# Output projection: residual added by an accumulating DMA instead of VectorE, with the residual copied ahead

## The diff under test

Before the query loop, 64 pairs of DMAs copy the own tokens of `x1h` into `x2h` through the two slabs in SBUF. In the output projection the residual is no longer loaded. ScalarE copies each PSUM result into a slab, and a DMA that adds to what it finds in DRAM (`accum_op=ALU.add`) puts it into `x2h`. These DMAs alternate between two semaphores, and a slab is written again once the DMA of two rounds ago, out of the same slab, is complete. The waits that named VectorE's add now name ScalarE's copy.

```diff
-              "xload0": "gpsimd", "xload1": "gpsimd", "xstore": "gpsimd"}
+              "xload0": "gpsimd", "xload1": "gpsimd", "xstore": "gpsimd",
+              "xsta": "gpsimd", "xstb": "gpsimd"}
...
-    def dma(self, stream, out, in_, waits=()):
+    def dma(self, stream, out, in_, waits=(), accum=False):
         e = STREAM_ENG[stream]
-        return self.emit(e, (lambda q, o=out, i=in_: q.dma_start(out=o, in_=i)),
-                         waits, 16, isem=stream)
+        if accum:
+            fn = lambda q, o=out, i=in_: q.dma_start(out=o, in_=i, accum_op=ALU.add)
+        else:
+            fn = lambda q, o=out, i=in_: q.dma_start(out=o, in_=i)
+        return self.emit(e, fn, waits, 16, isem=stream)
...
+    def store_q():
+        return [(s, pr.cnt[s]) for s in ("xstore", "xsta", "xstb") if pr.cnt[s]]
...
@@ after the K and V projections, before the query loop
+        pc = pr.cnt["xstore"]
+        for i2 in range(64):
+            of, ts2 = i2 // 2, i2 % 2
+            par = i2 % 2
+            w = [("xstore", pc), ("vector", prep_v)] if i2 == 0 else ([("xstore", pr.cnt["xstore"])] if i2 >= 2 else [])
+            gl = pr.dma("xload%d" % par, slabs[par],
+                        x1h_r[:, of, 256 + ts2 * 512:256 + (ts2 + 1) * 512], w)
+            pr.dma("xstore", x2h_r[:, of, ts2 * 512:(ts2 + 1) * 512], slabs[par],
+                   [("xload%d" % par, gl)])
+        precopy_done = pr.cnt["xstore"]
...
@@ output projection, each of 64 rounds per group of 8 heads
-                    xsem = "xload%d" % sli
-                    wld = [("vector", prep_v)] if (hp == 0 and gidx == 0) else []
-                    wld = wld + [("xstore", pr.cnt["xstore"])]
-                    gld = pr.dma(xsem, slabs[sli],
-                                 (x1h_r[:, of, 256 + ts2 * 512:256 + (ts2 + 1) * 512] if hp == 0
-                                  else x2h_r[:, of, ts2 * 512:(ts2 + 1) * 512]), wld)
...
                     if gidx >= 2:
-                        wmm.append(("vector", wo_ev[gidx - 2]))
+                        wmm.append(("scalar", wo_ev[gidx - 2]))
...
-                    ev = pr.emit("vector", lambda v, sli=sli, sl=slot: v.tensor_tensor(
-                        slabs[sli], sl[:, 0:512], slabs[sli], ALU.add),
-                        [("tensor", mmc), (xsem, gld)], 1)
+                    xsem = ["xsta", "xstb"][gidx % 2]
+                    ev = pr.emit("scalar", lambda s, sli=sli, sl=slot: s.activation(
+                        slabs[sli], sl[:, 0:512], ACT.Copy),
+                        [("tensor", mmc), (xsem, pr.cnt[xsem]), ("xstore", precopy_done)], 1)
                     wo_ev[gidx] = ev
-                    pr.dma("xstore", x2h_r[:, of, ts2 * 512:(ts2 + 1) * 512], slabs[sli],
-                           [("vector", ev)])
+                    pr.dma(xsem, x2h_r[:, of, ts2 * 512:(ts2 + 1) * 512], slabs[sli],
+                           [("scalar", ev)], accum=True)
```

More of the change, by code:

```diff
@@ L192, in ln_prep @@
             wld = list(entry) if i == 0 else ([("vector", apply2[i - 2])] if i >= 2 else [])
-            wld = wld + [("xstore", pr.cnt["xstore"])]
+            wld = wld + store_q()
             sem = "xload%d" % par
@@ L554, in feed @@
                         if h % 8 == 0 and h > 0:
-                            w.append(("vector", wo_done))
+                            w.append(("scalar", wo_done))
                         if h == 0:
@@ L690, in attn @@
                     if gidx >= 2:
-                        wmm.append(("vector", wo_ev[gidx - 2]))
+                        wmm.append(("scalar", wo_ev[gidx - 2]))
                     elif hp > 0:
-                        wmm.append(("vector", wo_ev[62 + gidx]))
+                        wmm.append(("scalar", wo_ev[62 + gidx]))
                     mmc = 0
@@ L702, in attn @@
                     womm_last = mmc
-                    ev = pr.emit("vector", lambda v, sli=sli, sl=slot: v.tensor_tensor(
-                        slabs[sli], sl[:, 0:512], slabs[sli], ALU.add),
-                        [("tensor", mmc), (xsem, gld)], 1)
+                    xsem = ["xsta", "xstb"][gidx % 2]
+                    ev = pr.emit("scalar", lambda s, sli=sli, sl=slot: s.activation(
+                        slabs[sli], sl[:, 0:512], ACT.Copy),
+                        [("tensor", mmc), (xsem, pr.cnt[xsem]), ("xstore", precopy_done)], 1)
                     wo_ev[gidx] = ev
-                    pr.dma("xstore", x2h_r[:, of, ts2 * 512:(ts2 + 1) * 512], slabs[sli],
-                           [("vector", ev)])
+                    pr.dma(xsem, x2h_r[:, of, ts2 * 512:(ts2 + 1) * 512], slabs[sli],
+                           [("scalar", ev)], accum=True)
             womm_prev_grp = womm_last
-            wo_done = pr.cnt["vector"]
+            wo_done = pr.cnt["scalar"]
             wo_ev = {62: wo_ev[62], 63: wo_ev[63]} if 63 in wo_ev else wo_ev
@@ L713, in attn @@
                 stage_wq(hp * 8 + 8, extra=[("tensor", womm_last)])
-                feed = make_qfeeder(hp * 8 + 8, extra_first=[("vector", wo_ev[63])])
+                feed = make_qfeeder(hp * 8 + 8, extra_first=[("scalar", wo_ev[63])])
                 feed(64)
@@ L719, in build @@
     ffn(x2h_r, out_r, OWN)
-    total_gps = pr.cnt["xstore"]
+    total_st = {s: pr.cnt[s] for s in ("xstore", "xsta", "xstb")}
     with nc.Block() as block:
@@ L737, in run @@
                 if e == "gpsimd":
-                    eng.wait_ge(sems["xstore"], total_gps)
+                    for s, v in total_st.items():
+                        if v:
+                            eng.wait_ge(sems[s], v)
             return run
```

## The program it belongs to

```python
x = x + 0.5 * ffn(layernorm(x))      # x: (2, 4096, 4096) float32
x = x + attn(layernorm(x))           # 32 query heads of 128, one K and V head
x = x + 0.5 * ffn(layernorm(x))
# attn: Q = x@Wq.T, K, V; rope; sliding windows of 512, sigmoid scores, normalised,
#       neighbouring windows blended; return out.reshape(B, S, HD) @ Wo.T
```

## Where the time went without the edit

| | |
|---|---|
| two timed runs | 5747.46 and 5908.42 us, median 5827.94 us |
| profiled execution, its own time | 5742.96 us |
| its span, slowest core (6) | 5741.4 us |
| cores | 5717.3 to 5741.4 us, mean TensorE clock 0.744 to 0.754 |
| busy: PE, VectorE, ScalarE, GpSimd | 58%, 20%, 20%, 9% |
| first matmuls of the K and V projections | after 1340 us |
| first store to `x2h`, last one | 1834.2 us, 5003.6 us |

### One profiled run, no edit

The page is one execution under the profiler, slowest core; times in us unless marked ns, Lnnn a source line. Parts: engine busy times, 40 slices in busy tenths (PEclk is TensorE's granted clock), DMA queues, the critical chain, the costliest instruction groups (busy, mean ns, idle before and its releaser), DMA issues.

```text
span 5741.4 us, 40504 instructions; the slowest of 8 cores (5717.3 to 5741.4 us)
## 1 busy us (share of the span) xinstructions
PE 3337.1 (58%) x14547; PEld 1514.0 (26%) x14804; DVE 1171.4 (20%) x1954; ACT 1172.4 (20%) x1401; POOL 525.5 (9%) x900
## 2 busy tenths in 40 slices
PE   2379999534565444655444555444555544326998
PEld 1134444222332111333111233111233211113443
DVE  3611111351222000222000122100122100042111
ACT  3312111231222000222000222100122100042232
POOL 0101111110000111000111000111000011110111
PEclk8689999767786655777566777566787666557999
DMA  4336556332111333110333211233211133333776
GB/s 119 98 88 176 168 170 178 106 103 75 37 37 46 104 109 114 53 44 24 105 108 108 66 44 30 88 106 102 89 41 44 55 104 103 114 103 97 221 216 183
DMA packets 641079, 570.93 MB, mean 99 GB/s; under 512 B 35953, under 2 KB 568690, under 8 KB 640626
## 3 DMA queue, kind: packets, MB, share of 16 engines
q1 hardware_dynamic: 556914, 283.07, 18.1%
q0 software_dynamic: 83968, 285.27, 15.5%
HBM read 459.18 MB, written 109.05 MB: 99 GB/s over the span
## 4 chain that ended last, share of the span: by engine, by line
DMA 38%; PE 33%; DVE 12%; issue 8%; ACT 6%; DVEq 1%; POOL 1%; SPq 0%; POOLq 0%; ACTq 0%
DMA arena<-x2h 14%; PE PS L415 12%; DMA x2h<-arena 10%; PE PS L558 7%; DMA arena<-wqT 5%; DMA arena<-x1h 4%; DVE arena L703 3%; PE PS L628 3%; DMA out<-arena 2%; PE PS L655 2%; ACT arena L256 2%; PE PS L613 2%; DVE arena L635 1%; DVE arena L646 1%; PE PS L659 1%
## 5 line engine op out<-in xcount | busy, mean ns | idle before, releaser
L696 PE MATMUL PS<-arena 128*128 128x512 bf16 x2004 | 870.9, 609 | 993.9 <-DVE arena L703 979.4
L256 ACT ACTIVATE arena<-arena 128x512 bf16<-128x512 f32 (+1 forms) x784 | 582.0, 765 | 2875.8 <-PE PS L696 1689.7
L415 PE MATMUL PS<-arena 128*128 128x512 bf16 x5015 | 1129.9, 380 | 28.2 <-ACT arena L256 20.7
L558 PE MATMUL PS<-arena 128*128 128x512 bf16 x1984 | 537.2, 409 | 316.4 <-ACT arena L608 246.3
L696 PEld LDWEIGHTS PS<-arena 128*128 128x128 bf16 x2048 | 262.2, 137 | 1600.2 <-issue 1591.4
L415 PEld LDWEIGHTS PS<-arena 128*128 128x128 bf16 x5120 | 502.1, 98 | 631.0 <-issue 31.3
L703 DVE TENSOR_TENSOR arena<-PS,arena 128x512 f32<-128x512 f32 x256 | 177.1, 692 | 1743.3 <-DMA arena<-x2h 1293.8
L43 POOL DMA_DIRECT2D x2h<-arena x256 | 140.1, 547 | 2798.2 <-DVE arena L703 2793.6
L558 PEld LDWEIGHTS PS<-arena 128*128 128x128 bf16 x2048 | 205.5, 103 | 555.9 <-issue 374.4
L635 DVE COPY arena<-PS 128x516 f32<-128x516 f32 (+1 forms) x160 | 94.2, 589 | 1153.7 <-PE PS L628 1153.7
L655 PE MATMUL PS<-arena 128*128 128x128 f32 x512 | 133.0, 349 | 231.4 <-DVE arena L650 231.4
(11 more groups left out here) (94 smaller groups left out, 2139.3 us busy)
## 6 DMA issues: line engine op xcount, KB each, us to landing
arena<-wbaseT SPq DMA_DIRECT2D x256, 512.0 KB, 5.8
arena<-wqT SPq DMA_DIRECT2D x256, 256.0 KB, 3.1
arena<-woT SPq DMA_DIRECT2D x256, 256.0 KB, 3.6
x2h<-arena POOLq DMA_DIRECT2D x256, 256.0 KB, 2.3
arena<-x2h POOLq DMA_DIRECT2D x256, 256.0 KB, 3.2
arena<-xin POOLq DMA_DIRECT2D x24, 1024.0 KB, 9.7
arena<-xin POOLq DMA_DIRECT2D x96, 256.0 KB, 3.8
x1h<-arena POOLq DMA_DIRECT2D x96, 256.0 KB, 2.6
```

Source lines behind the costliest of these rows:

```text
L256: c = pr.emit("scalar", lambda s, si=i % 2, d=dst_bf_ap: s.activation(d, wstage[si], ACT.Copy), wc, 1)
L415: pr.emit("tensor", lambda t, c=c, sl=slot, of=of, t0=t0, n=n: t.matmul(sl, wb[of % 2][:, c, :], xlnb[:, c, t0:t0 + n], start=(c == 0), st ...
L558: qmm[h] = pr.emit("tensor", lambda t, c=c, par=h % 2, hf=hf: t.matmul(PS1[:, hf * 512:(hf + 1) * 512], wqb[par][:, c, :], xlnb[:, c, 256 ...
L696: mmc = pr.emit("tensor", lambda t, gg=gg, of=of, ts2=ts2, sl=slot: t.matmul(sl[:, 0:512], wqb[of % 2][:, gg, :], wout8[:, gg, ts2 * 512:( ...
```

## A guess before measuring

The prediction took the slab's store, load and add in series in the output projection to bound the kernel; 5742 - 780 (gain there) + 10 (contention from the copy ahead) gave about 4970 us, range 4700 to 5300 us.

## On the chip

Faster: a run takes 15.9% less time than it did.

| | before | after |
|---|---|---|
| ratio of undisturbed executions | 1 | 0.8414, interval 0.8382 to 0.8446 |
| undisturbed executions | 5740.72 us the fastest | 4832.39 to 4875.46 us |
| median of all executions | 5760.71 us | 4984.73 us |
| profiled execution, its span | 5741.4 us (core 6) | 4850.5 us (core 4) |
| mean TensorE clock, by core | 0.744 to 0.754 | 0.813 to 0.823 |

What follows compares the result with a forecast made beforehand.

Steps and rivals of the forecast that it cites:

- the slab's round trip: Output projection: store, next load, then VectorE's add in series set a round of 7.05 us, not TensorE or bytes.
- The term before: Output projection before the change: 4 x 64 rounds of 7.05 us each, about 1800 us of the span.
- The term after: Output projection after: casts, 16 matmuls, copy and semaphores in series, 8 us a pair of rounds, gaining about 780 us.
- The clock: Output projection: busier TensorE gets the high clock part of the time; fully at 0.27 us a matmul, 6.4 us a pair.
- The accumulating DMA: Output projection's store: may take twice a plain store's 2.8 us and still be hidden, each slab having a pair's time.
- the copy ahead: Before the query loop: 370 us in its own chain, done before the first slab is wanted, costing some 10 us by contention.
- The rival: Output projection: accumulating DMAs need some 15 us each, a round takes 8 us, kernel about 5980 us; chance of slower 0.06.

## Looking back

### Why the prediction was right

**What bound the kernel.** The forecast said that the slab's round trip, store, then load, then VectorE's add, set a round of 7.05 us, not TensorE or bytes. This is the main cause of the outcome, and it is shown from both sides. With load, add and plain store kept, but four slabs and the loads issued two rounds ahead, the kernel took 4755 to 4778 us, ratio 0.8296, while the change itself gave 0.8414. With the change in place but only one accumulating DMA in flight it took 5420 us, against 5761 to 5782 before. So the change is fast because the transfers of two slabs overlap: a slab's DMA has to be complete only two rounds later, and not before the next round's result can be put into the other slab. Taking out the load and the add is one way to that, and worth about 6 of 16 points without the overlap.

**The size of it.** The term before, 256 rounds of 7.05 us, was read from one round; the mean of all is 7.49 us, so 256 x 0.44, about 110 us, was left out. The term after was taken as 8 us a pair of rounds, about halfway between 9.2 us at the low clock and 6.4 us at the query projection's pace; the mean is 7.3 us, 128 x 0.7, about 90 us more. Together the output projections gained 968 us where 780 was said. Both errors go the same way; the forecast is only about 120 us off because 77 us were lost elsewhere where 10 were forecast. That part of its nearness is luck.

**The clock.** That TensorE would be granted more once it waited less was right: 0.62 to 0.87 in this stage, 0.432 to 0.278 us a matmul, 2.5 us less in the 16 matmuls of a pair. It follows from the overlap and adds to it: with one DMA in flight the same 16 matmuls stand in the program, but a round took 5.7 us and the clock rose only to 0.72.

**The accumulating DMA.** The forecast let it take twice a plain store's 2.8 us and still called it hidden, since each slab has a pair's time. The condition held, a median of 5.1 us from issue to landing, but the conclusion did not: a plain store in its place made the kernel 3.0 points faster. A slab's trip also holds ScalarE's copy and the way to the issue, 1.1 us, so with landings of 3.7 to 6.6 us it takes 4.8 to 7.7 us of a pair's 7.3, and ScalarE waited in 25 of 63 rounds. And the load on the DMA engines was not counted: 117.8 us of all 16 in a stage of 227 us, more than load and store together took before (20.1% of 470 us = 94.5 us). That is the DMA's own work and not an effect of crowding: with only one in flight it was 30.6% of 363 us = 111 us, and a landing took 4.5 us. With it the engines were 0.80 busy, and `woT`'s slabs landed in 5.3 us instead of 3.7. Four slabs removed ScalarE's waits and gave only half a point, the intervals touching. So the load on the DMA engines, through late weights and a clock of 0.87 instead of 1.00, fits better than the latency of one DMA; no run changed the load alone, since the plain store shortens the landing too (2.9 us).

**What was given back.** Said: 10 us, in contention with the copy ahead. Measured: 77 us. The first store into `x2h` came at 1851 us instead of 1835 (medians of the 8 cores). That fits contention with the copy, which ran for 435 us where 370 was said and ended with 100 us to spare: from the first query matmul to the first store it took 426 us before and 440 us now, and 424 us in the run with load and add kept and four slabs, which has no copy. The changed kernel itself was not run without the copy. The larger part, 45 us in three places, the forecast lacked. Here is the end of the second output projection in the timeline, before (core 6) and after (core 4):

```profile
3179.56 1.15 ACT L256 ACTIVATE arena<-arena 128x512 bf16<-128x512 f32 x2 [17.10 <-PE PS L696]
...
3191.91 0.55 POOL L43 DMA_DIRECT2D x2h<-arena  x1 [4.70 <-DVE arena L703]
3192.36 1.39 ACT L256 ACTIVATE arena<-arena 128x512 bf16<-128x512 f32 x2 [2.51 <-DMA arena<-wqT]
...
3194.00 15.79 PE L558 MATMUL PS<-arena 128*128 128x512 bf16 x63 [14.54 <-ACT arena L256]
```

```profile
2749.94 1.14 ACT L263 ACTIVATE arena<-arena 128x512 bf16<-128x512 f32 x2
2750.56 0.84 POOL L45 DMA_DIRECT2D x2h<-arena  x1 [1.28 <-ACT arena L263]
2757.28 1.36 ACT L263 ACTIVATE arena<-arena 128x512 bf16<-128x512 f32 x2 [6.20 <-DMA arena<-wqT]
2761.17 1.39 ACT L263 ACTIVATE arena<-arena 128x512 bf16<-128x512 f32 x2 [2.52 <-DMA arena<-wqT]
2765.12 1.40 ACT L263 ACTIVATE arena<-arena 128x512 bf16<-128x512 f32 x2 [2.56 <-DMA arena<-wqT]
2766.66 15.69 PE L576 MATMUL PS<-arena 128*128 128x512 bf16 x64 [18.83 <-ACT arena L263]
```

The next queries' matmuls start 2.1 us after the last store before, and 16.1 us after it now; over all cores and the three places the medians are 2.2 and 15.1 us. From the first of their 8 weight casts to these matmuls it takes 14.4 us before and 16.7 us now, most of it waits for the weights (`wqT`) to land. Before, 6 of the 8 casts ran while the last two slow rounds waited for their slabs; now only the first two come before the last store's issue, and the rest stands in the open: about 13 us, three times. The 15 us after the last store are within what cores differ by (733 us on core 0, 753 us on core 4, in the same execution).

**The rival**, a kernel slower than before, needed 15 us per accumulating DMA; its landings took 3.7 to 7.6 us in the first two projections of core 4.

### What to carry to other kernels

When an engine waits each round for a load that waits for a store, look first for the missing overlap: more slabs, a semaphore for each, and a load issued after the store rather than before it on an in-order queue together gave at least as much here as moving the add into the DMA (ratio 0.8296 against 0.8414, and against 0.8359 where the accumulating DMAs had four slabs too, the intervals of these last two touching). An accumulating DMA saves a load and an engine's work, but its price in DMA engine time has to be put beside what it replaces. And a stage made faster loses the idle time in which the next stage's work used to be done.

### What the runs showed of the hardware

Accumulating 16.4 MB of float32 into DRAM took 117.8 us of 16 DMA engines, 2.8 times the plain store's 41.5 us, in 8984 packets against 4990 on that queue. In the trace's packet records the accumulating DMAs go in packets of 2048 bytes and the plain stores in packets of 4096, and the smaller ones take longer, 234 ns in the mean against 164: twice the packets, each 1.43 times as long, make up the factor. It also cost GpSimd 0.85 us to issue against 0.55. The Trainium skill, page "Collectives: The Full Stack", section "The bandwidth ceiling", says of the add in a ReduceScatter that it needs two source reads and so two read descriptors for each chunk. No run here shows that for these DMAs: their bytes are counted once, 16.4 MB as with the plain store, so the doubled number of packets comes from their halved size, and why a packet of half the size takes longer stays open.

TensorE's granted clock in the same stage, with the same matmuls, was 0.62, 0.72, 0.87 and 1.00 at rounds of 7.5, 5.7, 3.65 and 2.9 us (busy 45%, 49%, 61% and 63% of the stretch): the matmuls themselves became shorter, 0.432 to 0.230 us, as the waits between them went. Less waiting brought shorter matmuls here, so a microsecond of wait taken out was worth more than itself.
